# One-hots built once and stored, count matrices in the first pass, bf16 message parts in the sheaf stage

## The chip, the cores and the metric

The kernel runs on one core of a Trainium2 chip. The metric is the device time of one execution in microseconds (us). The engines are TensorE (PE, with PEld for its weight loads), VectorE (DVE), ScalarE (ACT), GpSimd (POOL) and SyncE (SP), which issues the transfers. A trailing q (PEq, SPq) is an engine's instruction queue.

## The reference

A graph network of four layers runs over 3125 nodes of 16 features and 103125 edges (`src`, `dst`). Each layer's result is added to its input and normalized. The first two layers and one of the two convolutions of the third, cut to what matters:

```python
# L0: y = x gathered twice, summed over the edges by source
msg = jnp.take(x, col, axis=0)
tmp = jnp.take(msg, col, axis=0)
out = jax.ops.segment_sum(tmp, row, num_segments=x.shape[0])
# L1 (sheaf): two reflections per edge, two message sums
F_s = householder(reflection(xs, xd))
F_d = householder(reflection(xd, xs))
L_sd = -jnp.einsum('eki,ekj->eij', F_s, F_d)
coef = deg_inv_sqrt[src] * deg_inv_sqrt[dst]
msg_s = coef[:, None] * jnp.einsum('eij,ej->ei', L_sd, xd)
msg_d = coef[:, None] * jnp.einsum('eji,ej->ei', L_sd, xs)
out = x - jnp.zeros_like(x).at[src].add(msg_s) - jnp.zeros_like(x).at[dst].add(msg_d)
# L2 (conv, twice): rows of src summed by dst
h = x @ W
msg = h[s] * norm[:, None]
out = jax.ops.segment_sum(msg, d, num_segments=n)
```

Here `reflection(a, b)` is a two-layer perceptron of 64 hidden values over both ends of an edge. Layer 3 is four EGNN layers with 128 hidden values, which the change leaves as they are.

## The kernel before

The nodes stand in 25 blocks (BLOCKS) of 125 (BN). `sort_edges` puts the edges into tiles of 256 slots, each tile holding edges of one source block; 4 tiles (GROUP) make a turn, 107 turns (TURNS) in all. A turn thus has 8 sub-tiles (NS) of 128 slots. Of every two tiles the first is "pure": each 64 of its slots (a chunk) have one destination block too, whose number is kept in `m.dst_block`. The second is "mixed": its edges go to any destination block. The source block of a tile is in `m.tile_block`. Both lists are read into registers of PE's queue when a turn needs them.

A gather of rows by source and a sum by destination are matrix products with one-hot matrices: a matrix of slots x 125 that has a one at the node's place in its block. Where the block is known, the sum goes into that block's columns of PSUM, at an address from a register. Where it is not (the destination of a mixed tile, and of every tile in the sheaf stage) the values are first spread to 25 blocks x 16 features by DVE (`wide`), and one fp32 matrix product of 400 columns adds them all. A row by destination that isn't known by block is fetched by POOL with an indirect transfer, 128 rows each.

All engines run their own program over the turns, tied by semaphores; nothing else sets the order. The stages in the order of the program:

- `sort_edges` (L221) sorts the edges and writes 4.28 MB of slot records, and the table `y_table` of x gathered once.
- `first_pass` (L645): per turn DVE builds one-hots (L148 to L154, fp32 for the source, bf16 for the destination), PE transposes them in fp32 (L772) along with the edge attributes (L774), ACT copies the transposes out of PSUM, and SP stores them to `one_hot_src_T`, `one_hot_dst_T` and `attr_parts_T` for the later stages, half a turn at a time (L685 to L690). POOL gathers a row of `y_table` for every slot: one index copy (L135) and 8 indirect transfers (L140). PE sums them by source (L787, fp32), and counts destinations (L783).
- `sheaf_edges` (L942): SP loads the stored one-hots, POOL gathers rows of the destination (L119, L125: 2 index copies, 8 transfers a turn), PE computes the hidden layer (`hidden`, L1011 to L1020), then the reflectors (L1030 adds the bias by a bf16 product, L1031 the fp32 product), DVE does the reflections, and builds the fp32 one-hot of the source again and `wide` (L1200) for all 8 sub-tiles, ACT the one-hot of the destination by distance and ReLU (L1096, L1100). PE's `sums` adds one product of 16 columns (L1039) and one of 400 (L1041) for each sub-tile.
- `conv_edges` (L1304), run as `conv1_edges` and `conv2_edges`: per half turn PE fetches rows of the source (L1388, 4 products) and sums: 2 wide fp32 products (L1399) for the mixed tile, and 4 bf16 products of 48 columns (L1405, three bf16 parts of each value) for the pure tile's chunks. POOL builds the fp32 one-hot of the mixed tile (L1350, L1355) after the sums that read the one before, ACT the one for the pure tile (L1435 to L1444), DVE masks the rows by half, reduces them and spreads them (L1470 to L1477).
- `embed`, `egnn_layers` and `read_out` follow.

## Time and profile before

| | us |
|---|---|
| median of 3 runs | 8916.5 (8910.16 to 8925.5) |
| the profiled execution | 8913.75 |
| its span, first to last instruction | 8912.0 |
| `sort_edges` | 0 to 1306 |
| `first_pass`, its turns | 1320 to 2480 |
| `sheaf_edges` | 2540 to 4165 |
| `conv1_edges` | 4190 to 4765 |
| `conv2_edges` | 4783 to 5358 |
| the EGNN layers and the read-out | 5360 to 8912 |

The page's busy shares are PE 84%, PEld 66%, DVE 60%, ACT 38%, POOL 60%. These are averages over stages of different make, so each stage has to be read by itself. Times in rows are from the start of the span; a group's idle time is that of its engine just before the group's instructions, with what ended it.

### The profile page before, as it was taken

Reading aid. Unit: us, or ns where it says so; the run is one execution under the profiler, and the core shown is the slowest. Engines: PE = TensorE matmul, PEld = TensorE weight load, DVE = VectorE, ACT = ScalarE, POOL = GpSimd, SP = SyncE. Lnnn points to the kernel's source line nnn. Section 1 sums busy time; section 2 is a strip of 40 time slices with the busy share of each in tenths; the row PEclk is TensorE's granted clock in tenths of the full one; section 3 lists DMA queues with packets and bytes.
Section 4 is the critical chain, followed back from the end, with each engine's and each line's share of the span. In section 5 each row is a group of like instructions: output and inputs, shape, how many; then the busy total and the mean of one; then the engine's idle time right before and its main releaser. Section 6 shows DMA issues by size and latency. Waiting matters only on the chain. (4 is left out here: it accounts for less than half of the span.)

```text
span 8912.0 us, 234298 instructions
## 1 busy us (share of the span) xinstructions
PE 7507.9 (84%) x59494; PEld 5893.2 (66%) x59495; DVE 5386.9 (60%) x17849; ACT 3410.5 (38%) x8546; POOL 5373.9 (60%) x6306
## 2 busy tenths in 40 slices
PE   2666648888879999998887887999899989989998
PEld 1444437777757777775444446888688878877886
DVE  6555556666668888886776774444544454445444
ACT  3111112222224444443444443444344444444443
POOL 1777767777746776674776773555355445544553
PEclk9999999999979999998999998999899999999999
DMA  1000002222222222221111112333233333333333
GB/s 35 4 4 4 4 26 49 49 50 48 49 51 57 57 58 57 57 57 40 49 49 42 48 48 80 96 97 90 80 96 96 82 89 96 97 75 96 97 96 65
DMA packets 589241, 539.39 MB, mean 61 GB/s; under 512 B 126969, under 2 KB 546054, under 8 KB 588806
## 3 DMA queue, kind: packets, MB, share of 16 engines
q1 hardware_dynamic: 453030, 351.01, 13.1%
q0 software_dynamic: 136160, 187.82, 10.6%
q8 instruction: 17, 0.28, 0.0%
q14 instruction: 34, 0.28, 0.0%
HBM read 472.30 MB, written 66.12 MB: 60 GB/s over the span
## 5 line engine op out<-in xcount | busy, mean ns | idle before, releaser
L1678 POOL DMA_INDIRECT egnn_rows_gathered<-egnn_table_of_dst,egnn_index_buf x1712 | 1628.2, 951 | 754.8 <-issue 418.6
L1763 PE MATMUL egnn_feature_psum<-egnn_edge_w,egnn_hidden 128*128 128x128 f32 x6848 | 1345.4, 278 | 0.3
L1767 PE MATMUL egnn_sum_psum<-egnn_one_hot_weighted,egnn_edge_features 128*128 128x125 f32 x6848 | 1311.1, 274 | 1.5 <-DVEq L1973 1.5
L1724 PE MATMUL egnn_hidden_psum<-egnn_one_hot_chunk,egnn_rows_of_src_parts 125*128 125x256 bf16 x5136 | 1247.8, 277 | 0.0
L1954 DVE TENSOR_TENSOR egnn_sums<-egnn_sums,egnn_sum_psum 128x125 f32 x1712 | 487.6, 285 | 1236.6 <-PE egnn_sum_psum L1767 1077.5
L1859 ACT ACTIVATE egnn_hidden<-egnn_hidden_psum,egnn_biases 128x512 f32<-128x512 f32 x856 | 589.0, 688 | 1660.6 <-PE egnn_feature_psum L1763 1642.7
L125 POOL DMA_INDIRECT heaf_edges_rows_gathered<-sheaf_table_of_dst,sheaf_edges_index_buf x856 | 956.9, 1118 | 377.7 <-issue 179.6
L1763 PEld LDWEIGHTS egnn_feature_psum<-egnn_edge_w,egnn_hidden 128*128 128x128 f32 x6848 | 1040.5, 192 | 44.1 <-issue 1.2
L1944 DVE TENSOR_SCALAR egnn_one_hot_weighted<-kept_iota,egnn_turn_records 128x125 f32<-128x125 f32 x3424 | 977.1, 356 | 141.2 <-DVE egnn_sums L1954 92.3
L351 POOL DMA_INDIRECT slot_table<-sort_edges_record_buf,sort_edges_row_buf x806 | 821.8, 1020 | 386.4 <-issue 244.1
L1767 PEld LDWEIGHTS egnn_sum_psum<-egnn_one_hot_weighted,egnn_edge_features 128*128 128x128 f32 x6848 | 1035.5, 192 | 2.2 <-ACT egnn_feature_psum L1864 2.2
L140 POOL DMA_INDIRECT first_pass_y_gathered<-y_table,first_pass_index_buf x856 | 815.4, 953 | 319.5 <-issue 233.8
L1729 PE MATMUL egnn_hidden_psum<-egnn_one_hot_dst_chunk,egnn_rows_of_dst_parts 125*128 125x64 bf16 x10272 | 883.4, 193 | 0.0
L1041 PE MATMUL heaf_edges_node_sum_psum<-_edges_messages_by_block,af_edges_one_hot_dst_low 128*125 128x400 f32 x1712 | 866.4, 598 | 0.0
L1399 PE MATMUL conv_edges_sum_psum<-conv_edges_rows_by_block,nv_edges_one_hot_dst_low 128*125 128x400 f32 x1712 | 778.2, 546 | 97.5 <-issue 63.0
L1355 POOL TENSOR_SCALAR nv_edges_one_hot_dst_low<-kept_iota,conv_edges_dst_low 128x125 f32<-128x125 f32 x856 | 788.1, 932 | 87.2 <-POOL conv_edges_dst_low L1350 87.2
L1729 PEld LDWEIGHTS egnn_hidden_psum<-egnn_one_hot_dst_chunk,egnn_rows_of_dst_parts 125*128 x10272 | 811.4, 99 | 36.0
L1672 POOL COPY egnn_index_buf<-kept_slot_records 128x4 int32 (+1 forms) x428 | 80.0, 187 | 1021.3 <-PE egnn_hidden_psum L1734 709.3
L1724 PEld LDWEIGHTS egnn_hidden_psum<-egnn_one_hot_chunk,egnn_rows_of_src_parts 125*128 x5136 | 470.4, 102 | 208.3 <-issue 196.4
L787 PE MATMUL first_pass_sum_psum<-first_pass_y_gathered,first_pass_one_hot_src 128*125 128x17 f32 x1712 | 432.7, 374 | 145.3 <-DMA first_pass_y_gathered<-y_table,first_pass_index_buf 143.9
L1405 PEld LDWEIGHTS _edges_sum_of_pairs_psum<-edges_row_parts_by_chunk,ges_one_hot_in_dst_block 128*125 128x125 bf16 x1712 | 231.2, 136 | 461.3 <-issue 365.4
L1864 ACT COPY egnn_feature_psum<-egnn_b_everywhere 128x512 f32<-128x512 f32 x856 | 504.9, 590 | 27.2
(380 smaller groups left out, 15730.5 us busy)
## 6 DMA issues: line engine op xcount, KB each, us to landing
egnn_one_hot_chunk<-one_hot_src_T SPq DMA_DIRECT2D x856, 125.0 KB
conv_edges_one_hot_chunk<-one_hot_src_T SPq DMA_DIRECT2D x428, 125.0 KB
egnn_one_hot_dst_chunk<-one_hot_dst_T SPq DMA_DIRECT2D x856, 62.5 KB
egnn_attr_chunk<-attr_parts_T SPq DMA_DIRECT2D x856, 36.0 KB
egnn_rows_gathered<-egnn_table_of_dst,egnn_index_buf POOLq DMA_INDIRECT x1712
one_hot_src_T<-first_pass_one_hot_srcT SPq DMA_DIRECT2D x214, 125.0 KB
heaf_edges_one_hot_chunk<-one_hot_src_T SPq DMA_DIRECT2D x214, 125.0 KB
first_pass_y_gathered<-y_table,first_pass_index_buf POOLq DMA_INDIRECT x856, 2.4
```

Source lines behind the costliest of these rows:

```text
L125: gp.indirect_dma_start(rows[:, s, :], None, table, bass.IndirectOffsetOnAxis(ap=idx[:, s:s + 1], axis=0)).then_inc(gathered[u], 16)
L140: gp.indirect_dma_start(rows[:, s, :], None, table, bass.IndirectOffsetOnAxis(ap=idx[:, s:s + 1], axis=0)).then_inc(gathered[s // SUBS], 16)
L351: gp.indirect_dma_start(m.slots, bass.IndirectOffsetOnAxis(ap=row_buf[:, h, j:j + 1], axis=0), rec_buf[:, h, j, :], None).then_inc(scatter ...
L1041: last = nc.tensor.matmul(psD[0:BN, 0:BLOCKS * F], dlo[:, s, :], wide[:, s, :, :].rearrange("p b f -> p (b f)"), start=False, stop=False, ...
L1355: last = nc.gpsimd.tensor_scalar(dlo[:, u, s, :], m.iota[:, 0:BN], low[:, u, s:s + 1], None, ALU.is_equal)
L1399: nc.tensor.matmul(psD[0:BN, 0:BLOCKS * F], dlo[:, u, s, :], wide[:, u, s, :, :].rearrange("p b f -> p (b f)"), start=False, stop=False, s ...
L1678: gp.indirect_dma_start(q_got[b][:, u, s, :], None, m.tab3, bass.IndirectOffsetOnAxis(ap=idx[b][:, u, s:s + 1], axis=0))\
L1724: return nc.tensor.matmul(psZ[u][:, v * TILE:(v + 1) * TILE], flat(rows[:, bass.ds(blk[t], 1), k, :]), ohT[b][:, t * TILE:(t + 1) * TILE], ...
L1729: nc.tensor.matmul(psZ[u][:, c * GSZ:(c + 1) * GSZ], flat(rows_d[:, bass.ds(dblk[u * CPT + c], 1), k, :]), odT[b][:, u * TILE + c * GSZ:u ...
L1763: return nc.tensor.matmul(psY[u][:, s * HID:(s + 1) * HID], hid[:, u, s * P:(s + 1) * P], w_2[:, :], start=False, stop=(s == SUBW - 1), sk ...
L1767: return nc.tensor.matmul(psS[u][:, s // SUBS * BN:(s // SUBS + 1) * BN], ef[:, 2 * b + u, s, :], oh[:, 2 * b + u, s, :], start=(s % SUBS ...
L1944: last = nc.vector.tensor_scalar(oh[:, 2 * b + u, s, :], m.iota[:, 0:BN], r[:, W_REL:W_REL + 1], r[:, W_EW:W_EW + 1], ALU.is_equal, ALU.mult)
```

## The change

`first_pass` builds every one-hot as bf16 in one buffer `hots` of 20 matrices a turn (HOTS): 8 of the source, 8 of the pure tiles' destinations (each 64-slot chunk apart), 4 of the mixed tiles' destinations. DVE does it with products of many matrices at once; slots without an edge have the value 0, so node numbers in the records are raised by one. SP stores the whole buffer, 625 KB a turn, to a new table `one_hots`, beside the three transposed tables, now a turn at a time from double buffers. DVE and ACT of turn i wait for the four stores of turn i-2. PE turns the one-hots over by bf16 products with the identity, and computes for each pure chunk a count matrix (how many edges lead from node to node, L839), which ACT copies out and PE multiplies with the destination block's rows of `y_table` (`pair_sums`). Only the 4 mixed sub-tiles are still gathered by POOL. The table `y_table` holds three bf16 parts of each value, split in `sort_edges`.

`sheaf_edges` loads the one-hots instead of building them, has the bias in PSUM before the products (a copy by ACT, so L1030 is gone), splits the messages into three bf16 parts on DVE, and sums them in bf16 products of 48 columns into known blocks: 16 a turn. The wide fp32 product and `wide` stay for the 4 mixed sub-tiles. `conv_edges` loads its one-hots too: POOL has no work there, ACT casts the mixed one to fp32 and copies the rows out of PSUM as bf16, and DVE no longer masks them.

The core of the diff (the stage of the first pass, the sums of the sheaf stage, and the sums of the convolution):

```diff
+                if not isinstance(i, int) or i >= 2:
+                    dve.wait_ge(summed, (i - 2) * 2 + 2)
+                    dve.wait_ge(stored[b], n * 64)
+                r = rec[b]
...
+                link(V.tensor_copy(hi, attr))
+                nodes = m.iota[:, 1:BN + 1]
+                tt(hots[b][:, 0:NS, :], nodes.unsqueeze(1).to_broadcast([P, NS, BN]),
+                   r[:, :, W_REL].unsqueeze(2).to_broadcast([P, NS, BN]), ALU.is_equal)
...
+                own = low_half[b][:, :, :, :].rearrange("p u s h -> p (u s h)")
+                tt(hots[b][:, NS:2 * NS, :], nodes.unsqueeze(1).to_broadcast([P, NS, BN]),
+                   own.unsqueeze(2).to_broadcast([P, NS, BN]), ALU.is_equal)
...
+                for u in range(2):
+                    at = 2 * NS + u * SUBS
+                    tt(hots[b][:, at:at + SUBS, :], nodes.unsqueeze(1).to_broadcast([P, SUBS, BN]),
+                       by_tile[:, u, 1, :].unsqueeze(2).to_broadcast([P, SUBS, BN]), ALU.is_equal)
+                tt(dhi[b][:, :, :], m.iota[:, 0:BLOCKS].unsqueeze(1).to_broadcast([P, NS, BLOCKS]),
+                   r[:, :, W_DHI].unsqueeze(2).to_broadcast([P, NS, BLOCKS]), ALU.is_equal)
...
+                dve.sem_inc(hot_ready, 1)
+                assert link.n == PER, link.n
...
+                pe.wait_ge(copied, i * 8 + (u * 4 + 4))
+                for c in range(CPT):
+                    last = nc.tensor.matmul(psC[0:BN, c * BN:(c + 1) * BN], h[:, NS + u * CPT + c, :],
+                                            h[:, u * Q + c // 2, :], start=True, stop=True)
+                last.then_inc(turned, 1)
+
...
+
+            def pair_sums(i, u, b):
+                blk = bounded(regs[b][2 * u:2 * u + 1])[0]
+                dblk = bounded(dst_regs[b][u * CPT:(u + 1) * CPT])
+                pe.wait_ge(copied, i * 8 + (u * 4 + 8))
+                for c in range(CPT):
+                    last = add_to(blk, pairs[u][:, c, :], flat(rows_y[:, bass.ds(dblk[c], 1), :]))
+                return last
...
+            def sums(u, s, b, blk, dblk):
+
+                def add_to(block, lhsT, slot, to):
+                    return nc.tensor.matmul(flat(of_block[:, bass.ds(block, 1), 0:MW]), lhsT,
+                                            parts[b][:, slot, to, :, :].rearrange("p k f -> p (k f)"), start=False, stop=False,
+                                            skip_group_check=True)
+
+                pure, mixed = 2 * u * SUBS + s, (2 * u + 1) * SUBS + s
+                nc.tensor.matmul(psP[0:BN, MIXED], dlo[b][:, u, s, :],
+                                 wide[b][:, u, s, :, :].rearrange("p b f -> p (b f)"), start=False, stop=False,
+                                 skip_group_check=True)
+                add_to(blk[2 * u], hots[b][:, pure, :], pure, 0)
+                add_to(blk[2 * u + 1], hots[b][:, mixed, :], mixed, 0)
+                for h in range(2):
+                    c = u * CPT + 2 * s + h
+                    last = add_to(dblk[c], hots[b][:, NS + c, :], pure, 1)
+                return last
```

```diff
+            link(ts(low[:, :, :], low[:, :, :], 1.0, None, ALU.add))
...
+            dve.wait_ge(y_in, 16 * BLOCKS)
+            dve.wait_ge(ones_set, 1)
+            dve.wait_ge(zeroed, 16 * PW)
+            split3(nc, link, tuple(yparts[:, :, k, :] for k in range(3)), ynode[:, :, :], ynode[:, :, :])
+            dve.sem_inc(y_split, 1)
...
-                    lows(before)
+            def lows(j, b, n):
+
+                if not isinstance(j, int) or j >= 2:
+                    act.wait_ge(summed, j - 1)
+                act.wait_ge(hots_in[b], n * 16 + 16)
+                nc.scalar.copy(dlo[b][:, :, :, :].rearrange("p u s f -> p (u s f)"),
+                               hots[b][:, 2 * NS:HOTS, :].rearrange("p q f -> p (q f)")).then_inc(low_ready, 1)
...
             def sums(i, u, b, load=None):
                 pe.wait_ge(spread_done, i * 2 + (u + 1 + 2))
-                pe.wait_ge(hot_ready, i * 2 + (u + 1))
-                pe.wait_ge(own_ready, i * 2 + (u + 1 + 2))
+                pe.wait_ge(low_ready, i * 2 + (u + 1))
                 dblk = bounded(dst_regs[b][u * CPT:(u + 1) * CPT])
                 for s in range(SUBS):
-                    nc.tensor.matmul(psD[0:BN, 0:BLOCKS * F], dlo[:, u, s, :],
+                    nc.tensor.matmul(psP[0:BN, MIXED], dlo[:, u, s, :],
                                      wide[:, u, s, :, :].rearrange("p b f -> p (b f)"),
                                      start=False, stop=False, skip_group_check=True)
-                    if s == 0 and load is not None:
-                        load_blocks(*load)
+                    if s == 1 and load is not None:
+                        load(i + 1, 1 - b)
                     for h in range(2):
-                        last = nc.tensor.matmul(of_pairs[:, bass.ds(dblk[2 * s + h], 1), 0:PARTS].rearrange("p o w -> p (o w)"),
-                                                own[:, u, s, :], parts[:, u, s, h, :], start=False, stop=False,
+                        last = nc.tensor.matmul(flat(of_pairs[:, bass.ds(dblk[2 * s + h], 1), 0:PARTS]),
+                                                hots[b][:, u * CPT + 2 * s + h, :], parts[:, u, s, :], start=False, stop=False,
                                                 skip_group_check=True)
                 last.then_inc(summed, 1)
```

Three places in the order of the instructions. The first is SP in the turn loop of `first_pass`. Before, for each half turn (`one_hot_srcT`, `attr_partsT` and `one_hot_dstT` are the transposed halves in SBUF):

```order
L685 ISA
L685 DMA one_hot_src_T<-first_pass_one_hot_srcT 125x512
L687 ISA
L687 DMA attr_parts_T<-first_pass_attr_partsT 36x512
L690 ISA
L690 DMA one_hot_dst_T<-first_pass_one_hot_dstT 125x256
L683 REGISTER_ALU
```

Now, for a turn, with the wait for all copies at L708:

```order
L707 ISA
L707 DMA one_hots<-first_pass_one_hots 128x2500
L708 ISA
L710 ISA
L710 DMA one_hot_src_T<-first_pass_one_hot_srcT 125x1024
L710 ISA
L710 DMA one_hot_dst_T<-first_pass_one_hot_dstT 125x512
L710 ISA
L710 DMA attr_parts_T<-first_pass_attr_partsT 36x1024
```

The store of the untransposed one-hots is new and stands ahead of the wait for the transposed ones; the other three moved to once a turn, with twice the columns.

The second is PE in `sheaf_edges`, the sums of one tile, in a turn's loop. Before, one tile of two sub-tiles and the start of the next tile's reflectors (`messages_by_block` is `wide`, `one_hot_dst_low` the mixed one-hot):

```order
L1036 REGISTER_ALU
L1039 ISA
L1039 MATMUL sheaf_edges_node_sum_psum<-sheaf_edges_messages_to_src,sheaf_edges_one_hot_src 125x16
L1041 MATMUL sheaf_edges_node_sum_psum<-heaf_edges_messages_by_block,sheaf_edges_one_hot_dst_low 125x400
L1039 MATMUL sheaf_edges_node_sum_psum<-sheaf_edges_messages_to_src,sheaf_edges_one_hot_src 125x16
L1041 MATMUL sheaf_edges_node_sum_psum<-heaf_edges_messages_by_block,sheaf_edges_one_hot_dst_low 125x400
L1026 REGISTER_ALU
L1030 MATMUL sheaf_edges_reflector_psum<-kept_b_parts,kept_ones 128x32
L1031 MATMUL sheaf_edges_reflector_psum<-kept_w_pair,sheaf_edges_hidden 128x32
```

Now, one tile's reflectors, the sums of a mixed sub-tile and its pure neighbour (`message_parts` are the bf16 parts), the next reflectors, and the first wide product of the next turn:

```order
L1170 MATMUL sheaf_edges_reflector_psum<-kept_w_pair,sheaf_edges_hidden 128x32 x2
L1182 MATMUL sheaf_edges_block_sum_psum<-heaf_edges_messages_by_block,sheaf_edges_one_hot_dst_low 125x400
L1177 MATMUL sheaf_edges_block_sum_psum<-sheaf_edges_message_parts,sheaf_edges_one_hots 125x48 x2
L1177 ISA
L1177 MATMUL sheaf_edges_block_sum_psum<-sheaf_edges_message_parts,sheaf_edges_one_hots 125x48
L1177 ISA
L1177 MATMUL sheaf_edges_block_sum_psum<-sheaf_edges_message_parts,sheaf_edges_one_hots 125x48
L1167 REGISTER_ALU
L1170 MATMUL sheaf_edges_reflector_psum<-kept_w_pair,sheaf_edges_hidden 128x32 x2
L1143 ISA x2
L1182 MATMUL sheaf_edges_block_sum_psum<-heaf_edges_messages_by_block,sheaf_edges_one_hot_dst_low 125x400
```

One wide product has taken the place of two for such a pair, the bias products are gone, and four products of 48 columns with an address from a register each (the ISA rows read it) have come.

The third is PE in `conv_edges`, the sums of a half turn. Before, the register loads stand between the first wide product and the products that use an address:

```order
L1399 MATMUL conv_edges_sum_psum<-conv_edges_rows_by_block,conv_edges_one_hot_dst_low 125x400
L1373 ISA
L1373 TENSOR_LOAD kept_tile_block
L1374 ISA
L1374 TENSOR_LOAD kept_dst_block_of_chunk
L1405 ISA
L1405 MATMUL conv_edges_sum_of_pairs_psum<-onv_edges_row_parts_by_chunk,v_edges_one_hot_in_dst_block 125x48
L1405 ISA
L1405 MATMUL conv_edges_sum_of_pairs_psum<-onv_edges_row_parts_by_chunk,v_edges_one_hot_in_dst_block 125x48
L1399 MATMUL conv_edges_sum_psum<-conv_edges_rows_by_block,conv_edges_one_hot_dst_low 125x400
```

Now one of them stands later, after the second wide product, and the other after the half's sums (not in these rows):

```order
L1543 MATMUL conv_edges_sum_of_pairs_psum<-conv_edges_rows_by_block,conv_edges_one_hot_dst_low 125x400
L1549 ISA
L1549 MATMUL conv_edges_sum_of_pairs_psum<-conv_edges_row_parts,conv_edges_one_hots_dst 125x48
L1549 ISA
L1549 MATMUL conv_edges_sum_of_pairs_psum<-conv_edges_row_parts,conv_edges_one_hots_dst 125x48
L1543 MATMUL conv_edges_sum_of_pairs_psum<-conv_edges_rows_by_block,conv_edges_one_hot_dst_low 125x400
L1516 ISA
L1516 TENSOR_LOAD kept_tile_block
```

The number of products is the same; the loads moved.

## Rows read from the trace of the kernel before

**Rows 1.** stretch, us, busy of PE, PEld, DVE, ACT, POOL, clock, DMA, GB/s

```profile
1320.00:2480.00 1160.00, 961.82 (x4708) 877.65 (x4709) 740.90 (x3422) 328.43 (x1070) 836.49 (x962) 1.00 0.24 49
2560.00:4160.00 1600.00, 1573.99 (x8935) 1140.67 (x8936) 1293.30 (x4387) 716.19 (x2558) 1091.30 (x1055) 0.91 0.23 56
4200.00:4770.00 570.00, 465.82 (x2586) 254.52 (x2585) 406.64 (x1279) 265.38 (x853) 425.67 (x636) 0.99 0.15 47
```

**Rows 2.** instruction groups of POOL in first_pass: count, busy, mean ns, idle before

```profile
L140 POOL DMA_INDIRECT first_pass_y_gathered<-y_table,first_pass_index_buf x856 | 815.4, 953 | 319.5 <-issue 233.8 <-POOL first_pass_index_buf L135 84.8 <-PE first_pass_sum_psum L787 0.9
```

**Rows 3.** timeline of PE in sheaf_edges

```profile
3000.19 0.49 PE L1011 MATMUL sheaf_edges_hidden_psum<-heaf_edges_one_hot_chunk,_sheaf_rows_of_src_parts 125*128 125x256 bf16 x3
3000.98 0.39 PE L1039 MATMUL heaf_edges_node_sum_psum<-af_edges_messages_to_src,sheaf_edges_one_hot_src 128*125 128x16 f32 x2
3001.21 0.92 PE L1041 MATMUL heaf_edges_node_sum_psum<-_edges_messages_by_block,af_edges_one_hot_dst_low 128*125 128x400 f32 x2
3001.97 0.29 PE L1039 MATMUL heaf_edges_node_sum_psum<-af_edges_messages_to_src,sheaf_edges_one_hot_src 128*125 128x16 f32 x2
3002.95 0.18 PE L1030 MATMUL eaf_edges_reflector_psum<-kept_b_parts,kept_ones 3*128 3x32 bf16 x1
3003.41 0.18 PE L1030 MATMUL eaf_edges_reflector_psum<-kept_b_parts,kept_ones 3*128 3x32 bf16 x1
```

**Rows 4.** instruction groups of POOL in sheaf_edges

```profile
L125 POOL DMA_INDIRECT heaf_edges_rows_gathered<-sheaf_table_of_dst,sheaf_edges_index_buf x844 | 945.5, 1120 | 372.6 <-issue 177.1 <-POOL sheaf_edges_index_buf L119 167.1 <-PE sheaf_edges_x_src_psum L1020 14.3
L119 POOL COPY sheaf_edges_index_buf<-kept_slot_records 128x4 int32 x211 | 145.9, 692 | 105.4 <-ACT sheaf_edges_x_dst L1113 104.4 <-issue 0.2
```

**Rows 5.** timeline of PE in conv1_edges, one turn of two halves

```profile
4600.87 0.26 PE L1388 MATMUL conv_edges_row_psum<-kept_conv_scaled_parts,conv_edges_one_hot_chunk 125*128 x4
4601.18 0.93 PE L1399 MATMUL conv_edges_sum_psum<-conv_edges_rows_by_block,nv_edges_one_hot_dst_low 128*125 128x400 f32 x2
4602.56 0.36 PE L1405 MATMUL _edges_sum_of_pairs_psum<-edges_row_parts_by_chunk,ges_one_hot_in_dst_block 128*125 128x48 bf16 x2 [0.45 <-issue]
4603.60 0.26 PE L1388 MATMUL conv_edges_row_psum<-kept_conv_scaled_parts,conv_edges_one_hot_chunk 125*128 x4
```

**Rows 6.** instruction groups of DVE in conv1_edges, 4200 to 4770 us

```profile
L1477 DVE TENSOR_TENSOR conv_edges_rows_by_block<-conv_edges_rows,v_edges_one_hot_dst_high 128x400 f32<-128x400 f32 x424 | 227.3, 577 | 0.0
```

**Rows 7.** instruction groups of DVE by form, in sort_edges

```profile
L504 DVE TENSOR_TENSOR sort_edges_hot_turn<-sort_edges_iota_bf,sort_edges_block 128x1300 bf16<-128x1300 bf16 x31 | 46.9, 1514 | 21.5 <-DVE sort_edges_row L614 21.0 <-DVE t_edges_pair_table_parts L85 0.5
```

**Rows 8.** instruction groups of DVE by form, in first_pass

```profile
L728 DVE CAST first_pass_attr_parts<-first_pass_attr_hi 128x96 f32<-128x96 bf16 x107 | 23.4, 219 | 381.2 <-PE first_pass_attr_T_psum L774 381.2
```

**Rows 9.** timeline of PE in first_pass: start us, length, engine, line

```profile
2021.76 0.42 PE L779 MATMUL first_pass_attr_T_psum<-kept_ident_bf,rst_pass_one_hot_dst_low 128*125 128x128 bf16 x2
2021.97 0.33 PE L783 MATMUL first_pass_degree_psum<-st_pass_one_hot_dst_high,rst_pass_one_hot_dst_low 128*125 128x25 bf16 x2
```

**Rows 10.** instruction groups of ACT by form, in sort_edges

```profile
L459 ACT CAST sort_edges_hot_T<-sort_edges_hot_T_psum 50x512 bf16<-50x512 f32 x62 | 35.9, 579 | 99.4 <-PE sort_edges_hot_T_psum L387 94.7 <-issue 4.8
```

**Rows 11.** timeline of SP in first_pass: the stores of half a turn

```profile
2002.21 0.26 SPq L685 DMA_DIRECT2D one_hot_src_T<-first_pass_one_hot_srcT  x1
2003.15 0.26 SPq L690 DMA_DIRECT2D one_hot_dst_T<-first_pass_one_hot_dstT  x1
```

**Rows 12.** waits of SP in first_pass: total us, times, longest

```profile
SPq L696 <- DMA one_hot_dst_T<-first_pass_one_hot_dstT: 211.0, 93, 2.8
```

**Rows 13.** instruction groups of PE in first_pass

```profile
L774 PE MATMUL first_pass_attr_T_psum<-kept_ident,first_pass_attr_parts 128*36 128x128 f32 x856 | 270.4, 418 | 0.0
```

**Rows 14.** instruction groups of PE in 67 us of sheaf_edges, clock 1.0

```profile
L1015 PE MATMUL sheaf_edges_hidden_psum<-kept_ident,heaf_edges_rows_gathered 128*128 128x128 f32 x38 | 7.5, 277 | 1.4 <-DMA heaf_edges_rows_gathered<-sheaf_table_of_dst,sheaf_edges_index_buf 1.4
```

**Rows 15.** 14 us at the start of sheaf_edges, columns as in the first

```profile
2575.00:2588.70 13.70, 13.70 (x55) 10.36 (x54) 11.44 (x40) 6.16 (x22) 10.49 (x10) 0.50 0.27 64
```

**Rows 16.** timeline of PE in those 14 us

```profile
2583.96 1.68 PE L1041 MATMUL heaf_edges_node_sum_psum<-_edges_messages_by_block,af_edges_one_hot_dst_low 128*125 128x400 f32 x2
2585.43 0.44 PE L1039 MATMUL heaf_edges_node_sum_psum<-af_edges_messages_to_src,sheaf_edges_one_hot_src 128*125 128x16 f32 x2
```

788 lines of the change are left out of this document (426 added, 362 removed).

## The prediction

> **What bounds the kernel now.** The table of stages comes first: the change works in `first_pass`, `sheaf_edges` and both `conv_edges`, 3900 of 8912 us, so each is read by itself. The windows of three stages show who works there [rows 1]: in the first pass TensorE is busy 962 of 1160 us and GpSimd 836, in the sheaf stage TensorE 1574 of 1600, in the first convolution TensorE 466 of 570 and GpSimd 426.
>
> *First pass.* 1160 us over 107 turns are 10.84 a turn. GpSimd's gathers tell why: 856 transfers at 953 ns are 7.62 a turn, their idle time of 319.5 us is 2.99 more, nearly all its own ("issue", some 0.31 between two transfers, and 0.80 after the index copy) [rows 2]. With that copy the engine's chain is 10.8: it bounds the turn.
>
> *Sheaf.* TensorE's timeline [rows 3] gives its pieces: one tile's hidden layer 0.79 (3000.19 to 3000.98), a sub-tile's two sums 0.98 (3000.98 to 3002.95 is two), one sub-tile's reflector 0.46. Four, eight and eight of them are 3.2 + 7.9 + 3.7 = 14.7: full. GpSimd is hardly faster [rows 4]: 8 x 1.120 + 2 x 0.692 + (372.6 + 105.4) / 105.5 = 14.9, of which 104.4 / 105.5 = 1.0 is waiting for ScalarE. So a turn is 14.9, and GpSimd's own chain 13.9. The reader should see that its transfers take 1.12 here and 0.95 in the first pass, its copies 0.69.
>
> *Convolutions.* Four wide spreads by DVE belong to a turn, so 424 in 570 us [rows 6] make 5.38 a turn. In TensorE's timeline [rows 5] the second half's products follow a first wide product only after 1.38 us (4601.18 to 4602.56), with 0.45 of "issue", the register loads; the wide one alone is 0.76 in the sheaf stage [rows 3].
>
> **The change, part by part.**
>
> *Sorting.* The split of y is four DVE instructions of 425 elements and one more pass of 1612 for the raised numbers: at 1514 / 1300 = 1.16 ns an element [rows 7] 2.0 + 1.9 = 4 us. Loading the bf16 table at the start of the first pass goes beside DVE's first turn. With some us for other ends I take +10.
>
> *First pass.* GpSimd keeps 4 of 8 transfers: 4 x 0.953 + 3 x 0.31 + 0.2 + 0.8 = 5.7 a turn, off the bound. What comes late next is a ring over two turns: DVE of turn i waits for all stores of turn i-2, builds, TensorE turns over, ScalarE copies, SP stores. DVE: two of 1000 elements at 1.16 ns, two of 250, one of 200 are 3.1; nine small ones at 0.22, like the copies of the parts [rows 8], 2.0; with handovers 5.3. TensorE: a bf16 product with the identity costs 0.105 here (two in 2021.76 to 2021.97) [rows 9]; 16 for half a turn are 1.6, then four sums at 0.125 (an estimate, with an address each), the loads at 0.6 (1.38 less 0.76 [rows 5]) to 0.9, eight small products at 0.1, 2.1 in all; the second half's copies by ScalarE are two of 512 columns at 0.58 [rows 10], one of 500 and one of 256, 2.1. From ready one-hots to the last copy: 1.6 + 2.1 + 0.5 + 2.1 = 6.3; I take 6.0, between 5.0 and 6.5. The stores of half a turn took from 2002.21 to 2003.41, then a mean of 211 / 93 = 2.3 to land [rows 11, 12]: 3.5 us for 223.5 KB. Now the three are 447 KB with the 625 KB of one-hots around them: no less than 3.5, no more than twice, 7.0; I take 5.2, since part of the 3.5 is issue. Sum with 0.3 for semaphores: 5.4 + 6.0 + 5.2 + 0.3 = 16.9 over two turns, 8.4 a turn. Ends: (4.9 + 5.0 + 3.5) / 2 = 6.7 and (5.4 + 6.5 + 7.0 + 0.5) / 2 = 9.7. Gain (10.84 - 8.4) x 107 = 261 (122 to 443).
>
> The first pass's fp32 transposes take 418 ns a piece [rows 13], where the same form takes 277 in a stretch of the sheaf stage whose granted clock is 1.0 [rows 14]: the durations read like the lower level, though the clock column says 1.00 [rows 1]. The Trainium skill, "TensorE: Matmul & The Clock Gate", Part 4 on the PE-mode transpose, says that transposes do not count as busy for the clock; the trace agrees with it by these 418 ns. By that rule plain products would bring the higher level, 5.0 in place of 6.0 in the ring, 0.5 x 107 = 54 us less.
>
> *Sheaf.* TensorE: hidden 3.2; reflectors without the bias 8 x 0.34 = 2.7 (0.46 less two thirds of the 0.18 that a bias product is long); four wide products 4 x 0.76 = 3.0 (3001.21 to 3001.97); sixteen products of 48 columns at 0.07 (4602.56 to 4603.60 holds four and one wide [rows 5]) to 0.125, 1.5; loads 0.6: 11.0 a turn. GpSimd's work is the same as before, so it becomes the bound: 13.9 as here, or 2 x 5.7 = 11.4 with the first pass's durations. Which one hangs on why its transfers are long. DVE builds half as much `wide` but splits messages, so it stays near two thirds busy; I take 13.3, near the row of this stage. Gain (14.9 - 13.3) x 107 = 171 (107 to 375).
>
> The Trainium skill, "SBUF — State Buffer", section "SBUF: two separate sides", states that DVE and GpSimd share a port pair under an exclusive lock, taken by a DVE instruction with two SBUF inputs too; 1.12 against 0.95 agrees. It speaks against this change: the first pass's new one-hots are such instructions, in place of ones with a single input. By it the gathers there would take 4 x 1.12 + 0.9 + 0.7 + 0.8 = 6.9 a turn, still below 8.4.
>
> *Convolutions.* GpSimd's one-hots (its chain between two sums) and the stall of the loads go; each half's chain is then ScalarE's cast and copy (442 columns, by the 0.58 for 512 and a start of its own for each, 0.8), DVE's reduction 0.3 and two spreads of 0.577 [rows 6], TensorE's sums 2 x 0.76 + 4 x 0.07 = 1.8, handovers 0.45: 4.5 a turn, both halves side by side. TensorE alone needs 2 x (1.8 + 0.31) = 4.2; above, the loads of the one-hots (375 KB) ahead of the second chunk may add 0.5. Gain (5.38 - 4.5) x 214 = 188 (81 to 252).
>
> *Sum,* against the profiled execution's 8913.75 (1.75 over its span, 2.75 below the median): 8913.75 - 261 - 171 - 188 + 10 = 8304, or some 8310 on the median's scale.
>
> **The rivals.**
>
> *All covers hold.* Stores and copies are short, gathers unstretched, TensorE the convolutions' floor: 443 + 375 + 252 - 10 = 1060 less, 7860. For it: each row exists in some stage. Against: three best ends at once.
>
> *Stores and loads collide.* 1.05 MB a turn are written in the first pass, and the sheaf stage loads 625 KB more each turn ahead of a chunk that TensorE waits for: all worst ends, 122 + 107 + 81 - 10 = 300 less, 8620. For it: the stores already take 3.5 us for a fifth as much. Against: DMA is 24% busy there.
>
> *The sheaf stage gains nothing.* DVE's chain of dependent reflections, or GpSimd at 13.9 with ScalarE's wait of 1.0 still in it, holds 14.9: 8475. For it: GpSimd's present sum is the turn.
>
> *Slower: TensorE, with gaps, falls to its lower clock.* At the start of the sheaf stage the granted clock was 0.50, 1.2 GHz [rows 15], and a wide product took 1.47 there (2583.96 to 2585.43) [rows 16] against 0.76. A turn of the convolution becomes 4 x 1.47 + 8 x 0.14 + 0.8 = 7.8, of the sheaf stage 5.0 + 4.2 + 5.9 + 2.5 = 17.6. Against the sum that is (7.8 - 4.5) x 214 + (17.6 - 13.3) x 107 = 1166 when all of both stages run so; the 610 gained are lost at 52% of it, and at 80% the time is 9240. Against: the convolution's clock was 0.99 with TensorE 82% busy [rows 1].
>
> **How the numbers follow.** Forecast 0.60, all covers 0.16, collision 0.12, no gain in the sheaf stage 0.08, slower 0.04. The forecast's own range is 8130 to 8450. 8000 to 8570 holds it, the sheaf case, half of the collision and a third of the best case: about 0.8. 0.2% is 18 us, about what a measurement of this kernel can tell from no change; it lies between the worst ends and the slower case, so faster 0.95, same 0.01, slower 0.04.
>
> **What would show it.** In the profile after: in `first_pass` half the gathers, DVE waiting for stores at the start of a turn, 8.4 us a turn; if GpSimd or DVE has no idle time there, the ring was wrong. In `sheaf_edges` TensorE with gaps of some 15% that end on gathered rows, transfers of 1.1 us; if they fall to 0.95, the turn is 11.4. In the convolutions no GpSimd, 4.5 a turn, TensorE waiting for DVE's spreads; if it waits for a chunk, the loads collide. A clock column near 0.5 anywhere would make the prediction wrong on the slow side.

## The result, and the profile after

The changed kernel takes 8629.9 us (median of 4 runs, 8620.95 to 8641.27) against 8913.33 for the kernel before: a ratio of 0.9682, interval 0.9664 to 0.970. It is faster, as forecast, but lies 60 us above the range's upper end and 320 above the predicted 8310. The profiled execution took 8641.27 us, with a span of 8639.5.

The stages, from the first transfer or product of a function to that of the next, as the two traces have them:

| stage | before, us | after, us | difference | predicted |
|---|---|---|---|---|
| `sort_edges` | 1306.3 | 1338.6 | +32.3 | +10 |
| `first_pass` | 1178.5 (10.82 a turn) | 1084.0 (9.87) | -94.5 | -261 |
| `sheaf_edges` | 1628.1 (14.92) | 1466.2 (13.35) | -161.9 | -171 |
| both convolutions, with their nodes | 1197.2 (5.26) | 1160.4 (5.08) | -36.8 | -188 |
| all else | 3602.0 | 3590.3 | -11.7 | 0 |

So the misses are 166 us in the first pass, 151 in the convolutions, 22 in the sort and 9 in the sheaf stage, less 12 elsewhere: 337, which is 8641 less the sum of 8304.

The windows of the three stages after (columns as in [rows 1]):

```profile
1360.00:2410.00 1050.00, 726.05 (x5949) 649.29 (x5950) 491.63 (x1372) 428.77 (x851) 437.64 (x530) 1.00 0.43 117
2490.00:3900.00 1410.00, 1172.29 (x7134) 870.00 (x7134) 896.73 (x3044) 372.84 (x1267) 988.92 (x1058) 0.78 0.40 111
3980.00:4515.00 535.00, 446.67 (x2526) 260.87 (x2525) 297.15 (x840) 135.34 (x420) 0.00 (x0) 0.99 0.42 126
```

In the first pass now no engine is full: TensorE, the busiest, has 726 of 1050 us. Something passes from hand to hand, and the waits say what (1400 to 2400 us: total, times, longest):

```profile
DVE first_pass_turn_records L754 <- DMA attr_parts_T<-first_pass_attr_partsT: 494.6, 99, 6.5
POOL first_pass_index_buf L725 <- PE first_pass_sum_psum L815: 404.0, 101, 4.6
PE first_pass_sum_psum L845 <- issue: 215.0, 101, 2.7
```

VectorE waits five microseconds in each turn for the stores of the turn before last: that is the ring of the forecast. But TensorE, inside the ring, stands 2.1 us a turn on "issue", which means that it waited for nothing the views show. The timeline of one ring, four engines in order of time (single rows; those between them are left out), has the place:

```profile
2003.67 0.20 DVE L754 COPY first_pass_turn_records<-kept_slot_records 128x80 f32 x1 [4.88 <-DMA attr_parts_T<-first_pass_attr_partsT]
2007.56 0.27 SPq L710 DMA_DIRECT2D one_hot_src_T<-first_pass_one_hot_srcT  x1
2008.72 0.68 PE L823 MATMUL irst_pass_one_hot_T_psum<-kept_ident_bf,first_pass_one_hots 128*125 128x128 bf16 x4 [0.72 <-DVEq L783]
2009.02 1.07 SPq L707 DMA_DIRECT2D one_hots<-first_pass_one_hots  x1
2009.19 0.58 PE L828 MATMUL _pass_one_hot_dst_T_psum<-kept_ident_bf,first_pass_one_hots 128*125 128x64 bf16 x4
2010.73 0.57 PE L815 MATMUL first_pass_sum_psum<-first_pass_y_rows,rst_pass_edges_of_chunks 125*125 x4
2013.62 0.58 PE L845 MATMUL first_pass_sum_psum<-st_pass_one_hot_dst_high,first_pass_one_hots 128*125 128x25 bf16 x4 [2.32 <-issue]
2014.47 0.67 PE L823 MATMUL irst_pass_one_hot_T_psum<-kept_ident_bf,first_pass_one_hots 128*125 128x128 bf16 x4
2016.70 0.58 ACT L901 CAST rst_pass_edges_of_chunks<-first_pass_chunk_psum 125x500 bf16<-125x500 f32 x1
2017.44 0.27 SPq L710 DMA_DIRECT2D one_hot_src_T<-first_pass_one_hot_srcT  x1
2023.40 0.20 DVE L754 COPY first_pass_turn_records<-kept_slot_records 128x80 f32 x1 [4.78 <-DMA attr_parts_T<-first_pass_attr_partsT]
```

From VectorE's start at 2003.67 its one-hots are ready at about 2008.6, ScalarE's last copy ends at 2017.28, and at 2023.40 VectorE may use the buffer again: 4.9 + 8.7 + 6.1 = 19.7, two turns of 9.87. Between the pair sums of L815 and the degrees of L845 the program has only `load_blocks`, two register loads of 4 and 8 block numbers. The views leave register instructions out, but the trace records them: here the two take a median of 1.63 and 1.65 us, where a load of 4 in this stage of the kernel before took 0.34, and the same two take 0.33 and 0.59 in the other stages. The rate of the DMA engines from 2000 to 2020 us, in slices of half a microsecond:

```profile
GB/s 102 153 192 314 391 391 237 161 86 18 13 0 0 0 0 0 37 74 78 78 123 151 231 314 411 364 203 156 50 28 3 0 0 0 0 0 53 78 82 82
```

A burst of stores begins at 2007.6 and has ebbed by 2014; the two loads stand at 2009.95 to 2011.72 and 2011.88 to 2013.57, inside it.

The sheaf stage, GpSimd's transfers [rows 4] and TensorE's wait for them (2500 to 3900 us):

```profile
L126 POOL DMA_INDIRECT heaf_edges_rows_gathered<-sheaf_table_of_dst,sheaf_edges_index_buf x840 | 888.7, 1058 | 370.4 <-issue 180.0 <-POOL sheaf_edges_index_buf L120 166.3 <-PE sheaf_edges_x_src_psum L1161 14.9
PE sheaf_edges_hidden_psum L1157 <- DMA heaf_edges_rows_gathered<-sheaf_table_of_dst,sheaf_edges_index_buf: 146.2, 102, 3.5
```

TensorE now waits for gathered rows, at a clock of 0.78: it has gaps, and GpSimd sets the turn. In the first convolution (4000 to 4500 us) the costliest waits are

```profile
ACT nv_edges_one_hot_dst_low L1583 <- DMA conv_edges_one_hots_dst<-one_hots: 223.1, 79, 3.6
DVE conv_edges_rows L1609 <- ACT conv_edges_row_parts L1585: 181.4, 133, 2.9
PE _edges_sum_of_pairs_psum L1543 <- DVE conv_edges_rows_by_block L1613: 49.5, 66, 1.3
```

ScalarE waits for a load of one-hots, VectorE for ScalarE, TensorE for VectorE: a chain that starts at a transfer.

### The profile page after: what moved, and what is told of

The parts are those of the page before. It is cut to its first block and busy times, and to the rows that moved or that the text cites. A ratio compares the mean times of both kernels' runs of the same rounds, so it can differ in the third digit from the quotient of the medians.

```text
span 8639.5 us, 220986 instructions
## 1 busy us (share of the span) xinstructions
PE 6870.9 (80%) x59081; PEld 5438.1 (63%) x59082; DVE 4568.7 (53%) x13691; ACT 2919.2 (34%) x6193; POOL 4065.5 (47%) x4594
## 5 line engine op out<-in xcount | busy, mean ns | idle before, releaser
L1815 POOL DMA_INDIRECT egnn_rows_gathered<-egnn_table_of_dst,egnn_index_buf x1712 | 1650.3, 964 | 754.2 <-issue 418.1
L126 POOL DMA_INDIRECT heaf_edges_rows_gathered<-sheaf_table_of_dst,sheaf_edges_index_buf x856 | 904.4, 1057 | 377.3 <-issue 183.1
L354 POOL DMA_INDIRECT slot_table<-sort_edges_record_buf,sort_edges_row_buf x806 | 850.1, 1055 | 390.4 <-issue 236.5
L1543 PE MATMUL _edges_sum_of_pairs_psum<-conv_edges_rows_by_block,nv_edges_one_hot_dst_low 128*125 128x400 f32 x1712 | 771.1, 552 | 143.0 <-DVE conv_edges_rows_by_block L1613 108.4
L1182 PE MATMUL eaf_edges_block_sum_psum<-_edges_messages_by_block,af_edges_one_hot_dst_low 128*125 128x400 f32 x856 | 527.3, 706 | 3.5 <-DVE heaf_edges_message_parts L1358 3.5
L1999 ACT ACTIVATE egnn_edge_features<-egnn_feature_psum 128x512 f32<-128x512 f32 x856 | 504.5, 589 | 3.4 <-PE egnn_feature_psum L1900 3.4
L731 POOL DMA_INDIRECT first_pass_y_gathered<-y_table,first_pass_index_buf x428 | 416.7, 974 | 188.0 <-issue 103.3
L1871 PE MATMUL egnn_hidden_psum<-kept_ident,egnn_rows_gathered 128*128 128x128 f32 x1712 | 500.1, 292 | 1.6 <-DMA egnn_rows_gathered<-egnn_table_of_dst,egnn_index_buf 1.6
L1613 DVE TENSOR_TENSOR conv_edges_rows_by_block<-conv_edges_rows,v_edges_one_hot_dst_high 128x400 f32<-128x400 f32 x856 | 454.1, 572 | 33.2
```

The source lines that it names most:

```text
L126: gp.indirect_dma_start(rows[:, s, :], None, table, bass.IndirectOffsetOnAxis(ap=idx[:, s:s + 1], axis=0)).then_inc(gathered[u], 16)
L354: gp.indirect_dma_start(m.slots, bass.IndirectOffsetOnAxis(ap=row_buf[:, h, j:j + 1], axis=0), rec_buf[:, h, j, :], None).then_inc(scatter ...
L1182: nc.tensor.matmul(psP[0:BN, MIXED], dlo[b][:, u, s, :], wide[b][:, u, s, :, :].rearrange("p b f -> p (b f)"), start=False, stop=False, sk ...
L1543: nc.tensor.matmul(psP[0:BN, MIXED], dlo[:, u, s, :], wide[:, u, s, :, :].rearrange("p b f -> p (b f)"), start=False, stop=False, skip_gro ...
L1815: gp.indirect_dma_start(q_got[b][:, u, s, :], None, m.tab3, bass.IndirectOffsetOnAxis(ap=idx[b][:, u, s:s + 1], axis=0))\
```

## The experiments

Theory after this reading: in the first pass the ring binds as forecast, but the register loads inside it are slowed by the stores; in the convolutions the 375 KB load comes too late for ScalarE's queue; the sheaf stage is GpSimd's. Rivals: slow stores alone make the first pass; TensorE's or VectorE's chain makes the sheaf stage. Single runs are read by the turn of the stage concerned (from the trace), since whole times of one kernel differ by up to 20 us.

**1. First pass without the loads, and with thin stores.**

```diff
                         pair_sums(i - 1, 1, 1 - b)
-                        load_blocks(i + 1, 1 - b)
...
+            load_blocks(1, 1)
```

```diff
-                sp.dma_start(of_turn(m.hots, i), hots[b][:, :, :].rearrange("p q f -> p (q f)")).then_inc(stored[b], 16)
+                sp.dma_start(of_turn(m.hots, i)[:, 0:2 * BN], hots[b][:, 0:2, :].rearrange("p q f -> p (q f)")).then_inc(stored[b], 16)
...
```

In the first, only the first two turns load. In the second, two of 20 one-hots are stored within the pass, and the rest is written after it.

> The changed kernel, with the two register loads of a turn taken out of the first pass's loop: the block numbers of the first two turns stand in the registers throughout, so its sums go to wrong blocks. Ring theory (a turn is half of DVE's building, TensorE with ScalarE, and the stores, 20.2 us in two turns, of which the two loads are 2.3): 17.9 in two turns, 8.9 a turn instead of 9.85, some 100 us less in all. Rival (the turn is what the stores' 1.05 MB take on the DMA engines): 9.8 a turn as before, within 10 us.

Measured: 8.76 us a turn, 8502.02 in all.

> The changed kernel, with 2 of the 20 one-hot matrices stored in each turn of the first pass (the table is then written behind the loop, every turn with the last one's matrices, so later stages read wrong one-hots and the whole time is not to be compared, only the loop's turn). If the stores make the register loads slow, these fall from 1.6 us each to 0.33 and 0.59 as in the other stages, and with shorter stores the turn is 8.7 or less. If the loads are slow for another reason (the place in the queue, a cold TensorE), they stay at 1.6 and the turn falls only by the shorter landing, to some 9.2. If the DMA engines are the bound, the turn falls by more than the ring allows, to 6 to 7.

Measured: 9.08 a turn; the loads 1.12 and 0.59 us. So the loads cost 1.1 us of the 9.87. With thinner stores the load of 8 is back at its quiet length; the load of 4, issued while the other 447 KB were still being stored, is not, and the turn stays above the 8.7 expected. That fits loads that are slow by the stores under way, but shows it only in part; experiment 9 shows more.

**2. Convolutions: the mixed one-hots in a buffer of their own.** Their load then waits for ScalarE's use of them two turns back, instead of for TensorE's last sums.

```diff
+                            sp.wait_ge(low_ready, (i - 2) * 2 + 2)
+                        sp.dma_start(mixed_hots[b][:, :, :].rearrange("p q f -> p (q f)"),
+                                     m.hots[one, :, 2 * NS * BN:HOTS * BN].rearrange("o p c -> (o p) c")).then_inc(mixed_in[b], 16)
...
-                                     m.hots[one, :, NS * BN:HOTS * BN].rearrange("o p c -> (o p) c")).then_inc(hots_in[b], 16)
+                                     m.hots[one, :, NS * BN:2 * NS * BN].rearrange("o p c -> (o p) c")).then_inc(hots_in[b], 16)
...
```

> The changed kernel, with the mixed one-hots of the convolutions loaded by a transfer of their own into buffers that ScalarE's casts free, and the pure ones waited for by TensorE. Theory (ScalarE's cast waits for a load that starts only after the sums two turns back, and its queue holds up the copy of the rows, so DVE and the sums): 4.5 to 4.7 a turn instead of 5.08, 80 to 120 us less in all. Rival (the sums, casts and spreads are a chain that long by themselves, or the chunk loads are): 5.0, less than 20 us.

Measured: 105 us less in the two stages, 4.59 a turn; 8518.1 us in all. In the waits (4000 to 4450 us) the transfer is gone and VectorE's wait behind ScalarE is 0.8 us each time (154.7 / 194), where it was 1.4 (181.4 / 133):

```profile
ACT nv_edges_one_hot_dst_low L1590 <- PE _edges_sum_of_pairs_psum L1555: 309.2, 193, 1.8
DVE conv_edges_rows L1616 <- ACT conv_edges_row_parts L1592: 154.7, 194, 1.6
```

So the late load at ScalarE was the cause. That it worked through ScalarE's order, the copy of the rows standing behind the cast that waits, is read from the program and from the waits: VectorE waited for that copy, while TensorE waited for the cast itself only 3.6 us in all (4000 to 4500 us of the changed kernel). A run with the two in the other order was not made.

**3. Sheaf: half the transfers, then the indices a turn ahead.** The first run gathers one of every two sub-tiles:

> The changed kernel, with 4 of 8 gathers a turn in the sheaf stage (the other rows are a constant 0.5, so the result is another one). If GpSimd's gathers bound the stage (13.4 us a turn, own chain 12.6), a turn falls to 11.5 or less, 200 us in all, TensorE's waits for gathered rows vanish and its clock rises from 0.78. If the bound is the chain of DVE and ScalarE, or TensorE at its lower clock, it stays above 12.8, less than 65 us.

Measured: 9.90 a turn. The other engines need no more than that, with TensorE's granted clock up from 0.78 to 0.99 (2500 to 3500 us); GpSimd makes 13.35. The second run keeps the work and makes the index copy of the next turn ahead of this turn's transfers:

```diff
+                    if ahead:
+                        indices(i + 1, h, 1 - b)
+                    for u in (2 * h, 2 * h + 1):
```

> The changed kernel, with GpSimd's index copies of the sheaf stage made one turn ahead into a second buffer, so that neither the copy nor the wait for it stands between the release of the rows' buffer and the first gather. If GpSimd's chain (12 gathers and what stands between) bounds the sheaf turn, the turn falls from 13.35 us to 11.8 to 12.3 us, 110 to 170 us less in the whole. Rival: the chain of TensorE, VectorE and ScalarE is as long as GpSimd's, and less than 30 us comes off.

Measured: 12.21 a turn, 8489.25 us in all; in GpSimd's group (2500 to 3780 us) the 0.8 behind each copy is gone, and the transfers take 1.00 in place of 1.06, which the edit was not meant to do and no run explains:

```profile
L1131 POOL DMA_INDIRECT heaf_edges_rows_gathered<-sheaf_table_of_dst,sheaf_edges_index_buf x839 | 840.5, 1002 | 241.1 <-issue 216.7 <-PE sheaf_edges_x_src_psum L1187 16.8 <-ACT sheaf_edges_x_dst L1291 7.6
```

**4. First pass: freeing VectorE, and one load in place of two.**

```diff
-                    dve.wait_ge(stored[b], n * 64)
+                    dve.wait_ge(hots_out[b], n * 16)
-                    act.wait_ge(stored[b], n * 64)
+                    act.wait_ge(stored[b], n * 48)
```

`hots_out` counts the one-hots' own store, `stored` the other three. The second run also has this:

```diff
-                pe.load(regs[b], m.tile_block[0:1, bass.ds(i * GROUP, GROUP)])
-                pe.load(dst_regs[b], m.dst_block[0:1, bass.ds(i * (2 * CPT), 2 * CPT)])
+                pe.load(regs[b] + dst_regs[b], blocks[0:1, bass.ds(i, 1), :].rearrange("o t w -> o (t w)") if not isinstance(i, int)
+                        else blocks[0:1, i, :])
```

> The changed kernel, with VectorE in the first pass waiting for the landing of the one-hots' own store alone, and ScalarE for the landing of the other three, before each writes its buffer of the turn before last again. If the ring of two turns binds (VectorE, TensorE, ScalarE, stores one after another), VectorE's part starts some microsecond earlier and the turn falls from 9.87 us to what TensorE needs with its slow register loads, about 6.75 + 2.3 to 3.3 = 9.0 to 9.4 us: 45 to 90 us less over 107 turns. Rival: ScalarE's copies, which the other three stores hold, are on the ring as much as VectorE is, and the turn stays at 9.85 us.

> As the run with VectorE freed, and TensorE loads its 12 block numbers of a turn from one table in one register load instead of two loads from two tables. If a slow load costs by the load (1.6 us each while stores are in flight), the turn falls to 8.4 to 8.6 us; if it costs by the number of registers, to about 9.1 us, no better than with VectorE freed alone.

Measured: 9.28 and 9.31 a turn, 8564.85 and 8556.5 us. VectorE's wait was worth 0.6 us a turn; the loads took 1.52 and 2.78 us as two, 4.52 as one. I read that as a price by the register, which experiment 8 refuted. GpSimd's transfers rose to 1.19 here. Rows of POOL and DVE from the timeline of the first run:

```profile
1543.68 1.46 POOL L734 DMA_INDIRECT first_pass_y_gathered<-y_table,first_pass_index_buf  x1 [0.80 <-POOL first_pass_index_buf L728]
1545.45 1.43 POOL L734 DMA_INDIRECT first_pass_y_gathered<-y_table,first_pass_index_buf  x1 [0.30 <-issue]
1547.18 0.96 POOL L734 DMA_INDIRECT first_pass_y_gathered<-y_table,first_pass_index_buf  x1 [0.30 <-issue]
1543.09 1.20 DVE L766 TENSOR_TENSOR first_pass_one_hots<-kept_iota,first_pass_turn_records 128x1000 bf16<-128x1000 f32 x1
1544.85 1.20 DVE L773 TENSOR_TENSOR first_pass_one_hots<-kept_iota,rst_pass_dst_low_by_half 128x1000 bf16<-128x1000 f32 x1
```

A transfer that starts inside one of the 1.20 us comparisons takes half as long again; the third, which starts beside small instructions, 0.96.

**5. Both costs gone.** VectorE freed and the loads left out, as above.

> The changed kernel with both of the first pass's costs taken away at once: VectorE waits for the one-hots' own store alone, and TensorE loads its block numbers in the first two turns only (so the sums go to wrong blocks). Alone, the first gave 9.28 to 9.31 us a turn and the second 8.76. If with loads TensorE binds and without them the ring over the stores, together the turn falls to TensorE's own work, 7.0 to 7.6 us. Rival: a third limit (GpSimd's gathers behind VectorE's instructions, or the stores themselves) holds it at 8.4 us or more.

Measured: 6.83 a turn, a little under the expected range. In the window (1400 to 2180 us) TensorE is busy 701 us and the pass's last product ends at 2107.5, so until then TensorE is full:

```profile
1400.00:2180.00 780.00, 701.17 (x5767) 626.54 (x5767) 502.01 (x1384) 411.80 (x821) 506.68 (x511) 0.97 0.56 153
```

Ring and loads cover each other: alone they give 0.6 and 1.1 us, together 3.0.

**6. The sort.** First the kernel before, with the new table beside its own:

> The kernel before, with a table of the size of the changed kernel's stored one-hots declared beside its own, of which only a small corner is written at the first pass's end. If the place or the size of the tables in memory is what made the sort 32 us longer, the sort stage ends at about 1335 us here and its scatters take 1.05 us in the mean instead of 1.02. If it is something else in the changed kernel, the stage ends at 1306 us as before and the whole stays at 8900 to 8915 us.

Measured: the stage ends at 1306.1; the table isn't it. (The whole took 8926.52 us, above the 8900 to 8915 expected; its sheaf stage was 12 us longer.) The sort is GpSimd's (its scatters and the 0.30 between them fill the stage). Timelines of a scatter beside VectorE's comparison, in the kernel before and then in the changed kernel:

```profile
640.14 0.96 POOL L351 DMA_INDIRECT slot_table<-sort_edges_record_buf,sort_edges_row_buf  x1 [0.30 <-issue]
641.41 1.42 POOL L351 DMA_INDIRECT slot_table<-sort_edges_record_buf,sort_edges_row_buf  x1 [0.30 <-issue]
640.23 1.51 DVE L504 TENSOR_TENSOR sort_edges_hot_turn<-sort_edges_iota_bf,sort_edges_block 128x1300 bf16<-128x1300 bf16 x1 [0.70 <-DVE sort_edges_row L614]
```

```profile
618.40 2.32 POOL L354 DMA_INDIRECT slot_table<-sort_edges_record_buf,sort_edges_row_buf  x1 [0.30 <-ACT sort_edges_row_buf L470]
618.11 1.51 DVE L507 TENSOR_TENSOR sort_edges_hot_turn<-sort_edges_iota_bf,sort_edges_block 128x1300 bf16<-128x1300 bf16 x1 [0.70 <-DVE sort_edges_row L623]
```

Before, a scatter had begun 0.09 us ahead of the comparison and ran through unharmed; only the next was caught, late. After, one begins 0.29 us behind and is held to the end.

```diff
-                link(hots(pair[:, :, :, :], bass.ds(i * TURN, TURN), TURN))
...
+                for t in range(2):
+                    for h in range(2):
+                        last = tt(pair[:, h * n:(h + 1) * n, t, :], iota_b[:, :].unsqueeze(1).to_broadcast(shape),
+                                  blk[:, t, bass.ds(i * TURN + h * n, n)].unsqueeze(2).to_broadcast(shape), ALU.is_equal)
+                link(last)
```

> The changed kernel, with VectorE's 1300-element comparison of a sort turn (1514 ns) written as four of 325 elements. A scatter of GpSimd that starts inside the long one ends about 1.09 us after it in the trace (2.31 or 1.91 us long, by turns, where others take 0.97), and one that starts just ahead of it isn't delayed. In the kernel before its start fell 0.08 us behind that of a scatter, so that only the next one was hit, late, and took 1.41 us. If this lock makes most of the sort's 32 us, pieces of about 0.4 us let GpSimd in between and the sort stage falls by 15 to 30 us (to 1309 to 1323 us). Rival: the lock costs the same in pieces, or the scatters' base time (0.971 against 0.958) makes the difference, and less than 6 us come off.

Measured: the stage ends at 1312.2, 26.4 us earlier, and scatters take 1.02 in the mean again, not 1.055; 8587.64 us in all. The 806 scatters of each trace tell what the 32 us are. Time above the median scatter, which is what the holds cost, sums to 49 us before, 67 in the changed kernel and 43 here: 18 of the 32 are the lock, and the pieces give back those and some that the kernel before had too. The median itself went from 0.959 to 0.972, 11 us more, of which this run gives back little (0.969); and the first scatter starts 3.8 us later, about what VectorE's added work takes. So the rival was right in part.

**7. All that helped, together** (the edits of 2, 4 with VectorE freed, 3 ahead and 6).

> The changed kernel with the three edits that helped alone (convolutions with the mixed one-hots in a buffer of their own, 105 us less; VectorE freed in the first pass, 60 us; sheaf indices a turn ahead, 137 us) and the sort's comparison in pieces (0 to 28 us). They lie in different stages, so they should add: 8630 - 302 to 330 = 8300 to 8328 us. Rival: a shorter stage changes TensorE's granted clock or VectorE's hold on GpSimd in the next, and 30 us or more of it are lost (8350 us or above).

Measured: 8335.84 us (5 runs), ratio 0.9357, interval 0.9344 to 0.937: between the two bounds, 8 us above the expected range. The stages add, to within some 10 us.

**8. Packed block numbers**, added to 7: three words of four 5-bit fields, one load of 3 registers, 18 register operations.

```diff
-                pe.load(regs[b], m.tile_block[0:1, bass.ds(i * GROUP, GROUP)])
-                pe.load(dst_regs[b], m.dst_block[0:1, bass.ds(i * (2 * CPT), 2 * CPT)])
+                pe.load(word_regs, words[0:1, i, :] if isinstance(i, int)
...
+                            pe.reg_alu(r, word, 5 * k, ALU.logical_shift_right)
```

> As the run of all edits together (8336 us, 9.30 us a turn in the first pass), and the 12 block numbers of a turn lie as four 5-bit fields in each of 3 words: TensorE's queue loads 3 registers and takes the fields out with 18 register operations (32 ns each in the trace). If a load costs by the register read (12 in one load took 4.5 us, 4 took 1.5), loads and fields are 1.1 + 0.6 = 1.7 us in place of 4.3, of which 2.45 lay on the turn; the turn falls to 6.85 to 7.6 us, near the 6.83 without loads, and the time to 8075 to 8155 us. Rival: the wait of the first read behind the stores is what costs, or the register operations are slow as well, and the turn stays at 8.5 us or above (8250 us or more).

Measured: slower than 7, 8493.7 us (ratio 0.9539, 0.9526 to 0.9552) and 11.03 a turn. The load of 3 registers took 4.43 us, as long as that of 12 in run 4; the operations took 0.097 apart, not 0.032. The theory of a price by the register fell. What the traces share is the place: whether one load or two, the last ends 5.4 to 6.0 us after the first store of a burst, when the rate has fallen off.

**9. The loads moved**, from behind the pair sums of the turn before to behind the second half's turning over, ahead of the next stores:

```diff
                         pair_sums(i - 1, 1, 1 - b)
-                        load_blocks(i + 1, 1 - b)
-                    else:
-                        load_blocks(1, 1)
...
                     if u:
+                        load_blocks(i + 1, 1 - b)
                         pair_sums(i, 0, b)
```

> The changed kernel with TensorE's two register loads of a turn in the first pass moved by half a turn: from behind the second half's pair sums of the turn before, which is where the stores of that turn begin, to behind the second half's turning over, some 2 us ahead of the next stores. What a load costs doesn't go by its registers (3 registers in one load took 4.4 us, 12 took 4.5). If a load waits behind the stores that are under way when it is issued (in the trace it ends when the stores' rate has fallen, 5 to 6 us after the first of them was issued), the two are back near 0.33 and 0.59 us, and the turn falls from 9.87 us to 8.8 to 9.1, near the 8.76 without loads. Rival: any traffic of this size slows a load wherever it stands, and the turn stays above 9.6 us.

Measured: 8.73 us a turn, 8518.08 in all, as without loads; the loads took 0.34 and 0.60 us in the median. The median hides two kinds of turn, which alternate. The load of 4 took 0.33 us in the median of 56 turns and 1.39 in that of the other 52 (the load of 8 0.59 and 1.16). All long ones were issued with 10 or more packets of stores under way, most of the short ones with none: the same instruction, in the same run, goes by the stores. Traffic of the other direction doesn't do it: in the convolutions of the changed kernel, where the transfers under way are loads into on-chip memory, 110 loads of 4 registers were issued with 10 or more packets under way and took 0.33 to 0.35.

That the turn is as short as without loads, although every second pair is still long, is the other half of what the place does: more work stands ahead of it. One long pair is issued at 1509.29 and ended at 1511.70. TensorE has the half's turning over to do until 1511.58, and what it waits for then is ScalarE's copy:

```profile
1510.89 0.69 PE L839 MATMUL first_pass_chunk_psum<-first_pass_one_hots 128*125 128x125 bf16 x4
1512.08 0.69 PE L815 MATMUL first_pass_sum_psum<-first_pass_y_rows,rst_pass_edges_of_chunks 125*125 x4 [0.49 <-ACT first_pass_attr_partsT L899]
```

At the old place the pair began at 2009.95 and the products ahead of it ended at 2011.30, so 2.3 us of TensorE were lost. The place is the only thing that was changed, then, but it works in two ways, and this run doesn't part them.

> All edits together (8336 us, 9.30 us a turn in the first pass) and the moved loads, without the packed words. If loads in the gap between two bursts of stores are cheap, the turn is TensorE's own 6.8 us and 0.9 for the loads, 7.3 to 8.2 us, and the time 8120 to 8220 us. Rival: in the shorter turn the bursts, which last some 6 us, reach the moved loads too, the turn stays at 8.8 us or above, and the time at 8280 us or more.

Measured: 8108.0 us (5 runs, 8100.95 to 8113.1), ratio 0.9102, interval 0.9089 to 0.9114: faster than both kernels, and under the expected range. The first pass is at 7.15 a turn. Its loads took 1.20 and 0.83 us, 2.0 in place of the 0.9 that the expectation counted on: in the shorter turn the bursts do reach them, as the rival had it, yet they don't hold the turn, because they are covered. TensorE is full (windows of the three stages), and the idle time left in it ends mostly on ScalarE (last line, 1390 to 2050 us):

```profile
1390.00:2050.00 660.00, 630.48 (x5193) 565.96 (x5191) 424.00 (x1209) 373.64 (x743) 465.47 (x464) 1.00 0.53 162
2200.00:3480.00 1280.00, 1063.30 (x7118) 797.76 (x7119) 900.50 (x3045) 371.60 (x1263) 931.16 (x1047) 0.85 0.42 122
3560.00:4020.00 460.00, 418.98 (x2400) 244.55 (x2398) 286.80 (x799) 130.30 (x400) 0.00 (x0) 1.00 0.47 139
PE first_pass_sum_psum L824 <- ACT first_pass_attr_partsT L908: 24.9, 68, 0.6
```

## Why the prediction was wrong

*First pass: the mechanism was right, two terms of the ring were mis-sized.* The ring was seen: VectorE waits for `stored`, GpSimd and TensorE have idle time, the gathers are halved. Of 5.4 + 6.0 + 5.2 + 0.3 = 16.9, VectorE's part measures 4.9 in place of 5.4; from ready one-hots to the last copy it is 8.7 in place of 6.0; from there to the landing 6.1 in place of 5.2, inside the bounds given. The step that failed is "the loads at 0.6 to 0.9", taken from a stage whose loads stand in no burst: here they take 3.3, so 2.4 to 2.7 more, and that part is 2.7 too long. The upper bound of 6.5 for that part was no bound, because the argument had priced the stores for SP and VectorE, and not for TensorE's own reading of the block numbers. Experiments 1, 5 and 9 show it from three sides.

*Convolutions: the step that failed is the half's chain of 4.5,* with ScalarE's part at 0.8. The chain itself is near that (4.59 a turn once the load is early), but the forecast placed the late load ahead of the second chunk, at 0.5 us on TensorE, and not ahead of ScalarE's cast, which holds the rows' copy behind it in order. Asking what is queued behind the waiting instruction would have shown it. That is 105 of the 151 us missed. Some 26 more lie in the starting point: 5.38 divides a window of 570 us by its spreads, but the last of them is at 4753.2, and the trace has 5.26 a turn.

*Sort: +10 measured +32.* The 4 us for VectorE were right (3.8). That a scatter's phase against a VectorE instruction can move was not considered, and cost 18; another 11 are the longer scatters that aren't held, whose cause is open.

*Sheaf: right in the mechanism, and in the number partly by luck.* 13.35 against 13.3, GpSimd's bound, gaps on gathered rows, transfers of 1.06. GpSimd's rows give the turn: 8 x 1.058 + 2 x 0.449 + (370.4 + 48.5) / 105 = 13.35. But 13.3 came from no sum; it was chosen between 13.9 and 11.4, nearer to the row of 1.12. That the copies would fall from 0.692 to 0.449 was not foreseen. Of the slower rival the condition came true, not the price: the clock is 0.78, but TensorE isn't the bound there.

*The rule of the clock gate* (the Trainium skill, "TensorE: Matmul & The Clock Gate", Part 4) was read to promise 54 us from plain products. They didn't come: the four turning-over products lie 0.12 apart in the timeline above (2008.72 to 2009.19; 0.107 in the median of the stage), not less than the 0.105 of [rows 9], the granted clock being 1.00 in both windows. The products of 25 columns (L845) lie 0.107 apart too, so here the spacing doesn't go by the columns. Each of these products brings a weight load of 0.109 (649.29 us for 5950); whether that sets the spacing was not tried. The two durations from which the forecast argued, 418 and 277, are also not of one form: the stationary operand has 36 columns in [rows 13] and 128 in [rows 14].

*The port rule* (the Trainium skill, "SBUF — State Buffer", "SBUF: two separate sides") agrees with the rows of the sort. A held scatter ends 1.10 us after VectorE's instruction (618.40 + 2.32 against 618.11 + 1.51), that is 0.13 and its own 0.97. The same section of the Trainium skill has a blocked transfer go on some 115 ns after VectorE's instruction has ended; the scatter agrees. The held gathers of experiment 4 end only 0.83 to 0.85 us after it, less than their own 0.96, so a part of them was done before or under the hold. It was used for a mean price per transfer; the sort shows that it is a matter of phase. In the changed first pass the transfers stayed at 0.97, since VectorE waited while they ran.

*The collision rival*, 8620, has nearly the right time, by luck. Half of its cause is right, the convolutions' late loads; the sheaf stage did not lose, and in the first pass the price was TensorE's, not the stores' own.

What stays open: why a scatter that isn't held takes 0.97 in place of 0.959 in the sort of the changed kernels, 11 us in all, which may also be what moved the phase; and by which path a register load waits behind stores.

## What to carry to other kernels

Before pricing a small instruction by a quiet stage, ask what traffic will be under way where it stands: moving two register loads by half a turn was worth 1.1 us of 9.9 (fewer of them met the stores, and more work stood ahead of them), and leaving them out next to a freed ring 2.4 of 9.28. Look at the single values and not at the median alone: the moved loads were short in every second turn only. When two costs lie in one ring, taking away either shows little; take away both before saying what a stage can do. A queue that takes instructions in order turns one late load into a late chain, so what stands behind the waiting instruction has to be named for each engine.

## What the runs showed of the hardware

A register load of TensorE's queue from on-chip memory takes 0.33 us (4 registers) or 0.59 (8) in quiet. In a burst of about 1 MB of stores it took up to 4.5, and then no longer by the number of registers (3 took 4.43, 12 took 4.52); beside loads into on-chip memory (110 cases with 10 or more packets under way) it took 0.33 to 0.35. Eighteen register operations of the same queue followed each other at 0.097 us, though each is recorded with 0.036. A scatter of GpSimd that starts 0.09 us ahead of a 1.51 us two-input comparison of VectorE wasn't delayed, and one that started 0.29 us behind it took 2.32 in place of 0.97.
